# Issuing a key tile's scores ahead of the value product of the tile before it

### Which function is being tuned?

```python
xn = _layernorm(x, axis=-1)
x = x + attn(xn, ...) + ffn(xn, ...)

# attn
q = apply_rope(q) * scale
k = apply_rope(k)
dots = jnp.einsum('bnih,bnjh->bnij', q, k)
mask = i[:, None] < i[None, :]
dots = jnp.where(mask, jnp.float32(-100000.0), dots)
attn = jax.nn.softmax(dots, axis=-1)
o = jnp.einsum('bnij,bnjh->bnih', attn, v)
return o.transpose(0, 2, 1, 3).reshape(b, l, d) @ Wo.T + bo

# ffn
gate_logits = jax.nn.softmax(x @ gate_w + gate_b, axis=-1)
weights = gate_logits * (gate_logits >= THRESHOLD)
weights = weights / sum(weights)
for e in range(E):
    out = out + weights[:, e:e + 1] * (x @ expert_w[e] + expert_b[e])
```

### What does the change do?

Within the loop over a window's tiles, the block with the value products of tile stage-1 moves from ahead of the block with the scores and exponentials of tile stage to behind it. The wait ahead of the value products now names the value that "ss" had after the exponentials of that very tile, kept in a new entry of `rel`, where it named the newest value of "ss" before. The instructions are the same ones in number and shape.

```diff
--- before.py
+++ after.py
@@ -520,22 +520,6 @@
                 for win in range(NWIN):
                     nkc = 4 * win + 4
                     for stage in range(nkc + 1):
-                        if stage >= 1:
-                            kc = stage - 1
-                            kb = kc % 2
-                            off = max(0, (kc - 4 * win) * 128)
-                            em.wait("t", "ss")
-                            em.op("t", lambda t, kb=kb, kc=kc, off=off, j=j,
-                                        last=(kc == nkc - 1):
-                                  t.matmul(P[6][0:65, off:512],
-                                           vhatg(j)[:, kc * 65: kc * 65 + 65],
-                                           ptA[kb][:, off:512], start=(kc == 0), stop=last))
-                            em.op("t", lambda t, kb=kb, kc=kc, off=off, j=j,
-                                        last=(kc == nkc - 1):
-                                  t.matmul(P[7][0:65, off:512],
-                                           vhatg(j)[:, (16 + kc) * 65: (16 + kc) * 65 + 65],
-                                           ptB[kb][:, off:512], start=(kc == 0), stop=last),
-                                  inc="st")
                         if stage < nkc:
                             kc = stage
                             kb = kc % 2
@@ -566,6 +550,23 @@
                                   sc.activation(ptB[kb][:, off:512], SB[kb][:, off:512], AF.Exp,
                                                 bias=negmh[:, GRP + j:GRP + j + 1]), inc="ss")
                             rel[("sexp", kb)] = em.val("ss")
+                            rel[("expv", j, kc)] = em.val("ss")
+                        if stage >= 1:
+                            kc = stage - 1
+                            kb = kc % 2
+                            off = max(0, (kc - 4 * win) * 128)
+                            em.wait_val("t", "ss", rel[("expv", j, kc)])
+                            em.op("t", lambda t, kb=kb, kc=kc, off=off, j=j,
+                                        last=(kc == nkc - 1):
+                                  t.matmul(P[6][0:65, off:512],
+                                           vhatg(j)[:, kc * 65: kc * 65 + 65],
+                                           ptA[kb][:, off:512], start=(kc == 0), stop=last))
+                            em.op("t", lambda t, kb=kb, kc=kc, off=off, j=j,
+                                        last=(kc == nkc - 1):
+                                  t.matmul(P[7][0:65, off:512],
+                                           vhatg(j)[:, (16 + kc) * 65: (16 + kc) * 65 + 65],
+                                           ptB[kb][:, off:512], start=(kc == 0), stop=last),
+                                  inc="st")
                     em.wait("s", "st")
                     em.wait_val("s", shsem[win % 2], 16 * rel.get(("shcnt", win % 2), 0))
                     em.wait_val("s", "ssum", 32 * rel.get(("sumcnt",), 0))
```

### Where does the old version spend its time?

The page is one execution under the profiler, slowest core; times in us unless marked ns, Lnnn a source line. Parts: engine busy times, 40 slices in busy tenths (PEclk is TensorE's granted clock), DMA queues, the critical chain, the costliest instruction groups (busy, mean ns, idle before and its releaser), DMA issues.

```text
span 4679.9 us, 34711 instructions; the slowest of 8 cores (4662.0 to 4679.9 us)
## 1 busy us (share of the span) xinstructions
PE 2976.0 (64%) x11720; PEld 1067.5 (23%) x11720; DVE 1088.6 (23%) x1902; ACT 1132.1 (24%) x2608; POOL 188.4 (4%) x365
## 2 busy tenths in 40 slices
PE   1386555578555536979924865555874555379799
PEld 1132111133111102434411321111331111034344
DVE  3353000044000023424433430000450000234243
ACT  4112444411344420000041124444114444200000
POOL 1000000000000001000000000000000000000000
PEclk9987555588555557989956875555885555589899
DMA  4111000000000003132121110000000000032322
GB/s 110 23 23 23 3 2 2 3 13 12 2 3 2 3 2 72 36 99 37 46 90 23 23 24 2 3 2 2 12 12 2 3 3 2 2 72 38 98 45 55
DMA packets 41819, 120.22 MB, mean 26 GB/s; under 512 B 8486, under 2 KB 8616, under 8 KB 36784
## 3 DMA queue, kind: packets, MB, share of 16 engines
q0 software_dynamic: 32432, 101.24, 10.3%
q1 hardware_dynamic: 9216, 16.78, 1.0%
HBM read 157.84 MB, written 16.78 MB: 37 GB/s over the span
## 4 chain that ended last, share of the span: by engine, by line
PE 59%; ACT 21%; DVE 9%; issue 6%; DMA 3%; POOL 1%; DVEq 0%; ACTq 0%; POOLq 0%; SPq 0%
PE P L674 22%; PE P L381 12%; ACT s_ptA L563 8%; PE P L551 8%; PE P L530 7%; ACT s_ptB L566 7%; PE P L535 5%; PE P L558 2%; DMA s_ws<-wex 1%; DVE s_t1b L412 1%; DVE s_t2b L415 1%; DVE s_vtmp L432 1%; DVE s_t1b L417 1%; DVE s_onT L638 1%; ACT s_xn_tok L301 1%
## 5 line engine op out<-in xcount | busy, mean ns | idle before, releaser
L530 PE MATMUL P<-s_ptA,s_UB 128*65 128x512 bf16 (+3 forms) x640 | 347.7, 543 | 972.6 <-ACT s_ptB L566 972.6
L674 PE MATMUL P<-s_ws,s_xnT 128*128 128x512 bf16 x4096 | 894.3, 382 | 104.0 <-DMA s_ws<-wex 104.0
L381 PE MATMUL P<-s_xnT,s_ws 128*128 128x512 bf16 x2560 | 676.0, 432 | 33.3 <-DMA s_ws<-wvn 27.9
L563 ACT ACTIVATE s_ptA<-P,s_negmh 128x512 bf16<-128x512 f32 (+3 forms) x640 | 398.5, 623 | 1161.2 <-PE P L551 612.6
L674 PEld LDWEIGHTS P<-s_ws,s_xnT 128*128 128x128 bf16 x4096 | 402.8, 98 | 595.4 <-issue 120.0
L695 DVE SCALAR_TENSOR_TENSOR s_UB<-P,s_wcol,s_UB 128x512 f32<-128x512 f32 x512 | 384.6, 751 | 614.0 <-PE P L674 614.0
L551 PE MATMUL P<-s_UB 64*128 64x512 bf16 (+3 forms) x1280 | 461.6, 541 | 2.0 <-DVE s_negmh L509 2.0
L566 ACT ACTIVATE s_ptB<-P,s_negmh 128x512 bf16<-128x512 f32 (+3 forms) x640 | 394.1, 616 | 0.0
L381 PEld LDWEIGHTS P<-s_xnT,s_ws 128*128 128x128 bf16 x2560 | 273.3, 109 | 428.2 <-issue 205.1
L535 PE MATMUL P<-s_ptB,s_UB 128*65 128x512 bf16 (+3 forms) x640 | 364.6, 570 | 0.0
L394 DVE SCALAR_TENSOR_TENSOR s_t1b<-P,s_bkp,s_Ct 128x512 f32<-128x512 f32 x64 | 48.0, 751 | 1357.3 <-PE P L381 1357.3
(11 more groups left out here) (110 smaller groups left out, 1635.9 us busy)
## 6 DMA issues: line engine op xcount, KB each, us to landing
s_ws<-wex POOLq DMA_DIRECT2D x36, 1024.0 KB, 8.1
s_UB<-x POOLq DMA_DIRECT2D x32, 512.0 KB, 3.7
s_UB<-x POOLq DMA_DIRECT2D x64, 256.0 KB, 6.9
out<-s_UB SPq DMA_DIRECT2D x64, 256.0 KB, 2.2
s_ws<-wqp POOLq DMA_DIRECT2D x16, 256.0 KB, 5.2
s_ws<-wqs POOLq DMA_DIRECT2D x16, 256.0 KB, 6.6
s_ws<-wkp POOLq DMA_DIRECT2D x16, 256.0 KB, 7.4
s_ws<-wks POOLq DMA_DIRECT2D x16, 256.0 KB, 8.1
```

What stands on the lines that cost most here:

```text
L381: t.matmul(psum[:, 0:512], sl[:, woff + fc * 128: woff + (fc + 1) * 128], xnT[:, fc * L + win * 512: fc * L + (win + 1) * 512], start=(fc ...
L530: t.matmul(P[6][0:65, off:512], vhatg(j)[:, kc * 65: kc * 65 + 65], ptA[kb][:, off:512], start=(kc == 0), stop=last))
L563: sc.activation(ptA[kb][:, off:512], SA[kb][:, off:512], AF.Exp, bias=negmh[:, j:j + 1]))
L674: t.matmul(bank[:, 0:512], src[:, fc * L + tt * 128: fc * L + (tt + 1) * 128], wslot[slot][:, fc * 512:(fc + 1) * 512], start=(fc == 0), s ...
```

### How long did it take before?

| what | value |
|---|---|
| time, median of 3 runs | 4694.07 us (4681.85 to 4776.43) |
| the profiled execution, its own time | 4681.81 us |
| its span on the slowest core (core 7) | 4679.9 us |
| PE busy | 2976.0 us (64%) |
| ACT busy | 1132.1 us (24%) |
| DVE busy | 1088.6 us (23%) |
| chain that ended last, by engine | PE 59%, ACT 21%, DVE 9% |
| mean granted TensorE clock, all cores | 0.702 to 0.703 |

### Faster or slower?

Faster: a run takes 21.9% less time than it did.

| | before | after |
|---|---|---|
| median of 10 runs, us | 4687.15 (4680.37 to 4835.13) | 3661.99 (3657.92 to 3916.49) |
| profiled execution, its own time | 4681.81 | 3657.24 |
| span of its slowest core | 4679.9 | 3655.4 |
| the four attention stages together | 2077.0 | 1055.8 |
| everything else in the span | 2602.9 | 2599.6 |

The ratio is 0.7813, with a 95% interval of 0.7803 to 0.7823: 22% faster.

What follows compares the result with a forecast made beforehand. An attention tile was held bound by the two-tile loop and TensorE's own work, 1.55 us, then by ScalarE's 1.27 at a higher clock. The sum was 4694 - 700 (waits) - 160 (clock) = 3830 us, range 3680 to 3970.

Steps and rivals of the forecast that it cites:

- its mechanism: In attention, tile k is scored ahead of the value product of tile k-1, while that tile is in ScalarE.
- The loop over two tiles: Tiles below the diagonal: the four steps, 3.09 us, span two tiles as score buffers return every second tile; 1.55 us each.
- of the other 774 us I expect nine tenths to go, about 700: TensorE's waits in attention, 972.6 us, without the 199 us at window ends: about 700 us saved.
- The clock's term: Attention's granted clock rises from 0.50 inside longer windows and falls again at their ends: 160 us saved.
- two thirds of 250 us: Share counted on of the clock's possible gain in attention, off-diagonal and diagonal tiles together: 160 us.
- the lower end of the range: 3680 us for the kernel, if the clock in attention is high nearly throughout.
- the first term: Waits of TensorE in attention, outside the window ends, that the new order removes: about 700 us.
- ScalarE's bound: With the clock up, ScalarE's two exponentials limit an attention tile to 1.27 us.
- The way to no gain: Exponentials of tile k released only with the value product after its scores; about 4690 us, given little; within 2% 0.02.

### Why was the prediction wrong, though its mechanism held?

The prediction was 3830 us, 3680 to 3970; the kernel took 3661.99, ratio 0.7813. It named the right mechanism and the right direction, and sized one term too small.

**The main cause is the overlap of TensorE with ScalarE in attention.** Before, each key tile went scores, exponentials, value products, strictly in turn, 3.09 us a tile below the diagonal at a granted clock of 0.50. After, TensorE does the next tile's scores and the last tile's value products while ScalarE is in the exponentials: 1.51 to 1.58 us a tile at the same clock, 1.215 at a clock of 1.00. The four attention stages fell from 2077.0 to 1055.8 us, which is the whole gain. Hiding the value products alone is not enough: with one score bank for each head instead of two, where only they run beside the exponentials, a tile took 2.11 us and the kernel 4167.68. (Hiding the scores alone was not tried.) And the exact wait is what hides them: with the block moved but waiting for the newest exponentials, the tile was back at 3.08 us and the kernel took 4599.69.

**The loop over two tiles was right.** The prediction halved the 3.09 us of the four steps, since a score bank returns every second tile, and said 1.55 us. Measured at the low clock: 1.51 and 1.58.

**The step that failed was "of the other 774 us I expect nine tenths to go, about 700".** The prediction started from the 972.6 us that TensorE waited for exponentials, set 3.11 us at each of the 64 window ends aside as staying (199 us; in the trace these first waits come to 183), and took a tenth off the rest for no stated reason. What the new order is worth by itself shows in windows that had a clock of 0.50 on both sides. A window of 8 tiles went from 26.23 us to 16.07. TensorE's idle time in it fell from 12.28 to 3.02 us (26.23 - 13.95, 16.07 - 13.05). The prediction's rule gives 0.9 x (12.28 - 3.11) = 8.25 us for this window; 10.16 were saved, because all inner waits but one of 0.44 us went, the wait at the window's end shrank as the second tile's scores moved into it (3.00 to 2.57), and TensorE's records themselves got shorter by 0.90: the end of a matmul that was followed by a wait now lies under the next one. A window of 4 tiles went from 13.03 to 8.56 us, 4.47 less. With 3.09 - 1.55 us for each further full tile, windows of 12 and 16 tiles save about 16.3 and 22.5 us at the low clock; the four windows of a pair of heads then save 53.4 us and the 16 pairs about 855. So the overlap was put at 700 us and was worth about 855. That is an estimate, since no window of 12 or 16 tiles stayed at the low clock. The list of waits does not show it: over the whole kernel it fell by 717.5 us only, because at the high clock TensorE waits for ScalarE again.

**The clock's term, 160 us, came out about right.** 1021.2 less 855 leaves 166 us, by the same estimate. Its two thirds of 250 us had no row behind them, and neither had the part of the 250 that fell to the diagonal tiles, so some of the closeness is luck. The granted clock in attention rose from 0.50 to 0.76, not to the near-constant high level that the lower end of the range stood for; so the range failed through the first term, not this one. The order comes first and the clock second: with extra matmuls (fillers) behind the scores, the old order had the clock at 1.00 in full tiles and still took 2.43 us a tile, 1752.2 us in attention and 4401.25 in all. What remained of the clock's price was measured as well: with ten fillers at each window's end the clock in attention went to 0.97, attention to 988.2 us and the changed kernel to 3593.44. The clock's 166 and these 68 us make 234, where the prediction had 250 for a clock that is high throughout.

The Trainium skill, "TensorE: Matmul & The Clock Gate", Part 1, describes a gate on this clock: "the default state is throttled, and activity releases the throttle". The traces agree: 0.50 while TensorE waits in every tile, 0.76 without those waits, 0.97 with the window ends filled too. With one score bank, where 0.52 us of waiting was left in each tile of 2.11, it stayed at 0.50.

**ScalarE's bound was put at 1.27 us a tile; it is 1.215.** The 1.27 ran from the first exponential's start to the second's end; with no pause between tiles the next record begins before that end. On 384 tiles below the diagonal that is at most 21 us.

**The way to no gain did not occur.** It would have needed the exponentials to be released only behind the value products. In the changed kernel's trace they are released by the scores, and in full tiles at the high clock they do not wait at all.

### What carries over to other kernels?

Where two engines alternate on a chain of tiles and the list of waits shows nearly one whole step of the other engine per tile, issue the next tile's producer ahead of this tile's consumer, let the consumer wait for exactly its own tile's value, and check that the buffers allow it: each of the three was needed here. To size it, take the loop that remains (the steps divided by the number of buffers) and each engine's own work, and check the sum on one whole window with its first and last tiles, rather than taking a share of the listed waits. Price a clock rise by itself, because the idle time that goes may be what held the clock down.

### What was not expected?

The share of TensorE's records in a stretch did not tell its clock. With one score bank a tile below the diagonal had a wait of 0.52 us in 2.11, and a run of six such tiles stayed at 0.50:

```profile
661.44:674.14 12.70, 9.62 (x24) 1.93 (x25) 0.00 (x0) 7.59 (x12) 0.00 (x0) 0.50 0.02 5
```

That is 76% of the time in records, at the 1.2 GHz level. The old order with fillers (three extra matmuls behind the scores of each full tile) had 3.92 of 6.20 us, 63%, at 1.00, the 2.4 GHz level. Records are longer at the low clock (0.61 us against 0.38 for the same matmul), so a low clock makes an engine look busier. What decides between the two levels was not tried.
